# Graph attention kernel: input rows loaded a slot ahead, attention dots and scores placed elsewhere in the slot

**Profile.** The page is one execution under the profiler, slowest core; times in us unless marked ns, Lnnn a source line. Parts: engine busy times, 40 slices in busy tenths (PEclk is TensorE's granted clock), DMA queues, the critical chain, the costliest instruction groups (busy, mean ns, idle before and its releaser), DMA issues.

```text
span 1684.9 us, 34698 instructions
## 1 busy us (share of the span) xinstructions
PE 1557.9 (92%) x10560; PEld 1411.2 (84%) x10560; DVE 1383.2 (82%) x3550; ACT 1210.2 (72%) x2095; POOL 1148.5 (68%) x1553
## 2 busy tenths in 40 slices
PE   3999999999999899999999999989999999999995
PEld 2888888888888888888888888878888888888885
DVE  6688878888888788887887888788888888888874
ACT  5677777777777677667777677667777777777753
POOL 3367767775676666665666566676777787877786
PEclk9899999999999999999999999999999999999998
DMA  6422242223221321122112211221122211221121
GB/s 209 157 88 76 76 137 89 76 85 129 89 76 60 107 86 51 51 69 83 51 52 80 72 51 51 97 80 64 51 82 81 90 64 65 87 101 63 64 64 51
DMA packets 72940, 137.13 MB, mean 81 GB/s; under 512 B 7216, under 2 KB 44976, under 8 KB 72752
## 3 DMA queue, kind: packets, MB, share of 16 engines
q1 hardware_dynamic: 72752, 134.90, 23.7%
HBM read 101.33 MB, written 33.55 MB: 80 GB/s over the span
## 4 chain that ended last, share of the span: by engine, by line
DVE 36%; PE 30%; issue 24%; POOL 4%; ACT 3%; DMA 1%; DVEq 1%; POOLq 0%; ACTq 0%; SPq 0%
PE ps_hid L771 10%; PE ps_acc L838 10%; DVE hid_lo L997 6%; PE ps_turn L785 5%; DVE dot_junk L900 5%; DVE h L981 4%; DVE dot_junk L903 3%; DVE score L916 3%; PE ps_turn L850 3%; DVE stats L958 3%; DVE mv L962 2%; POOL rstd L456 2%; ACT hid_hi L682 2%; DVE h L975 2%; DVE ps_acc L975 2%
## 5 line engine op out<-in xcount | busy, mean ns | idle before, releaser
L838 PE MATMUL ps_acc<-w_hi,hid_hi 128*128 128x256 f32 x1536 | 449.2, 292 | 66.4 <-DVE h L981 56.9
L838 PE MATMUL ps_acc<-w_hi,hid_lo 128*128 128x256 f32 x1536 | 434.3, 283 | 0.0
L838 PE MATMUL ps_acc<-w_lo,hid_hi 128*128 128x256 f32 x1536 | 434.3, 283 | 0.0
L675 ACT ACTIVATE hid<-ps_hid,b_col 128x512 f32<-128x512 f32 x384 | 263.1, 685 | 166.6 <-PE ps_hid L771 164.8
L838 PEld LDWEIGHTS ps_acc<-w_hi,hid_hi 128*128 128x128 f32 x1536 | 291.3, 190 | 81.2 <-DVE h L981 66.6
L771 PE MATMUL ps_hid<-ht_hi,w_hi 128*128 128x512 f32 x768 | 315.8, 411 | 0.0
L454 POOL TENSOR_TENSOR var<-mv,eps_t 128x2 f32<-128x2 f32 x224 | 70.1, 313 | 358.2 <-DVE mv L962 358.0
L771 PE MATMUL ps_hid<-ht_hi,w_lo 128*128 128x512 f32 x768 | 305.1, 397 | 0.0
L771 PE MATMUL ps_hid<-ht_lo,w_hi 128*128 128x512 f32 x768 | 304.6, 397 | 0.0
L997 DVE TENSOR_TENSOR hid_lo<-hid,hid_hi 128x512 fp32r<-128x512 f32 x288 | 263.3, 915 | 48.4 <-ACT hid_hi L682 48.1
L838 PEld LDWEIGHTS ps_acc<-w_lo,hid_hi 128*128 128x128 f32 x1536 | 292.1, 190 | 0.0
(11 more groups left out here) (75 smaller groups left out, 3497.3 us busy)
## 6 DMA issues: line engine op xcount, KB each, us to landing
adj_t<-in_adj SPq DMA_DIRECT2D x16, 1024.0 KB, 6.9
x_mid<-x_new SPq DMA_DIRECT2D x32, 512.0 KB, 3.0
no_edge<-masks SPq DMA_DIRECT2D x32, 512.0 KB, 4.7
x_t<-x_mid SPq DMA_DIRECT2D x32, 512.0 KB, 4.2
x_res<-x_mid SPq DMA_DIRECT2D x32, 512.0 KB, 5.2
x_t<-in_x SPq DMA_DIRECT2D x16, 512.0 KB, 6.3
masks<-no_edge SPq DMA_DIRECT2D x16, 512.0 KB, 3.0
x_res<-in_x SPq DMA_DIRECT2D x16, 512.0 KB, 7.3
```

The lines of the kernel that those rows point to most:

```text
L675: nc.scalar.activation(hid[:, k % G_RING, :], ps_hid[k % F1_BANKS][:, :], ACT.Gelu, bias=b1_col[:, u.layer, k:k + 1]).then_inc(hid_set, st ...
L838: mm = nc.tensor.matmul(ps_acc[pair][:, half * D:(half + 1) * D], g[:, k, cols], w[:, k, :], start=(n == 0), stop=(n == len(terms) - 1))
```

**Old kernel.**

| | before |
|---|---|
| median of 3 runs | 1687.68 us |
| profiled execution, its own time | 1686.65 us |
| span in the profile | 1684.9 us |
| TensorE (PE) busy | 1557.9 us, 92% |
| VectorE (DVE) busy | 1383.2 us, 82% |
| ScalarE (ACT) busy | 1210.2 us, 72% |
| GpSimd (POOL) busy | 1148.5 us, 68% |
| granted TensorE clock, mean | 0.989 of full speed |

**Task.**

```python
# x: (16, 512, 256) f32, adj: (16, 512, 512) int32; three layers, D = 256, hidden width 1024
mask = adj.astype(float32) + eye(512) > 0
h0 = x
for l in range(3):
    si = x @ attn_w[l, :256]
    sj = x @ attn_w[l, 256:]
    scores = si[:, :, None] + sj[:, None, :] + attn_b[l]
    scores = where(scores >= 0, scores, 0.2 * scores)
    scores = where(mask, scores, -inf)
    attn = softmax(scores, axis=-1)
    agg = einsum('bij,bjd->bid', attn, x)
    h = layernorm(x + agg, g1[l], beta1[l])
    ff = gelu(h @ W1[l] + b1[l], approximate=False) @ W2[l] + b2[l]
    x = layernorm(h + ff, g2[l], beta2[l])
return layernorm(h0 + x)          # no gain and no offset
```

**Patch.** The rows of a unit are loaded one slot earlier, into one of two buffers of `x_t`, and a slot gets a further unit `n`, the one behind `w`. On VectorE the dots of tiles 0 to 2 of `n` are placed at the slot's end, behind `h_lo`, and the dots of tile 3 of `w` after chunk 1; they stood after chunks 1 and 2. The scores stand at chunks 4, 4, 5 and 6 with the shifts behind the last; the last one and the shifts stood behind the residual of the second pair. TensorE spreads s_j at chunk 3 instead of 6. ScalarE does its leaky step ahead of the split of `x`. GpSimd scales the first two rows of `prev` ahead of the first norm's reciprocal root. The probabilities are written over the scores, and `prob` is gone.

```diff
@@ -57,6 +57,9 @@
         return self.at >= n * UNIT
+
+    def loads_of_parity(self):
+        return self.at // (2 * UNIT) + 1
@@ -120,7 +123,7 @@
         no_edge = sb("no_edge", [P, NT, N], BF16)
-        x_t = sb("x_t", [P, NT, D])
+        x_t = sb("x_t", [P, 2, NT, D])
         x_hi = sb("x_hi", [P, NT, D], F32R)
@@ -130,7 +133,6 @@
         score = sb("score", [P, NT, N])
-        prob = sb("prob", [P, NT, N])
         denom = sb("denom", [P, NT])
@@ -183,7 +185,7 @@
         adj_in = sem("adj_in")
-        x_in = sem("x_in")
+        x_in = [sem("x_in_even"), sem("x_in_odd")]
         x_res_in = sem("x_res_in")
@@ -274,8 +276,8 @@
-            for i in range(-2, L * B + 2):
-                slot(unit(i - 2), unit(i - 1), unit(i), unit(i + 1), unit(i + 2))
+            for i in range(-3, L * B + 2):
+                slot(unit(i - 2), unit(i - 1), unit(i), unit(i + 1), unit(i + 2), unit(i + 3))
@@ -305,17 +307,22 @@
                     sp.wait_ge(stored, layer_before)
-                    sp.dma_start(tile[:, :, :].rearrange("p t d -> p (t d)"), source).then_inc(signal, 16)
+                    sp.dma_start(tile.rearrange("p t d -> p (t d)"), source).then_inc(signal, 16)
                 else:
-                    sp.dma_start(tile[:, :, :], source).then_inc(signal, 16)
-
-            def load_prepare(u):
+                    sp.dma_start(tile, source).then_inc(signal, 16)
+
+            def load_rows(u):
+
                 source, layer_before = source_of_x(u)
+                if u.has_before(2):
+                    sp.wait_ge(dotted, u.at - UNIT)
+                    sp.wait_ge(x_lo_set, u.at - UNIT)
+                load_x(x_t[:, u.parity], source, layer_before, x_in[u.parity])
+
+            def load_mask(u):
                 at = u.at
...
                     adj_source = node_rows(adj_rows, u.graph16 * (N // UNIT))
-                    if u.is_first():
-                        load_x(x_t, source, layer_before, x_in)
                     if u.has_before():
@@ -328,11 +335,6 @@
                         .then_inc(masked, 16)
-                if u.has_before():
-
-                    sp.wait_ge(dotted, at)
-                    sp.wait_ge(x_lo_set, at)
-                    load_x(x_t, source, layer_before, x_in)
@@ -348,7 +350,7 @@
                     sp.wait_ge(y1_set, at)
-                load_x(x_res, source, layer_before, x_res_in)
+                load_x(x_res[:, :, :], source, layer_before, x_res_in)
@@ -392,17 +394,18 @@
             sp.dma_start(attn_b_bc[:, :], attn_b.partition_broadcast(P)).then_inc(attn_in[0], 16)
-            load_prepare(Unit(0, 0, 0, B))
+            load_rows(Unit(0, 0, 0, B))
+            load_mask(Unit(0, 0, 0, B))
             load_weights(0)
...
-            def slot(old, prev, u, v, w):
+            def slot(old, prev, u, v, w, n):
                 if v and v.first_of_layer() and v.layer > 0:
                     load_weights(2 * v.layer + 1)
-                if w and not w.is_first():
-                    load_prepare(w)
+                if n and not n.is_first():
+                    load_rows(n)
                 if v:
@@ -413,6 +416,8 @@
                     store_mask(w)
+                if n and not n.is_first():
+                    load_mask(n)
                 if prev and last(prev):
@@ -445,7 +450,7 @@
                 pool.wait_ge(x_hi_set, u.at + UNIT)
-                tt(x_lo[:, :, :], x_t[:, :, :], x_hi[:, :, :], ALU.subtract).then_inc(x_lo_set, UNIT)
+                tt(x_lo[:, :, :], x_t[:, u.parity], x_hi[:, :, :], ALU.subtract).then_inc(x_lo_set, UNIT)
@@ -564,6 +569,8 @@
                     add_b2(u)
+                if prev:
+                    scale_rows(prev, 0)
                 if old and last(old):
@@ -573,11 +580,9 @@
                 if prev:
-                    scale_rows(prev, 0)
+                    shift_rows(prev, 0)
                 if v:
                     rstd_of(v.at, 1, moments1, mv1, var1, rstd1, rstd1_set, 4)
-                if prev:
-                    shift_rows(prev, 0)
                 if v and v.first_of_layer() and v.layer > 0:
@@ -630,19 +635,18 @@
                 if u.has_before():
-                    act.wait_ge(turned, u.at)
                     act.wait_ge(recip_set, u.at)
...
                     act.wait_ge(leaked, u.at + steps(t + 1, NT))
-                    nc.scalar.activation(prob[:, t, :], score[:, t, :], ACT.Exp, bias=shift[:, t:t + 1],
+                    nc.scalar.activation(score[:, t, :], score[:, t, :], ACT.Exp, bias=shift[:, t:t + 1],
                                          accum_out=denom[:, t:t + 1]).then_inc(prob_set, steps(1, NT))
...
             def split_x(u):
-                act.wait_ge(x_in, u.at + UNIT)
+                act.wait_ge(x_in[u.parity], u.loads_of_parity() * UNIT)
                 if u.has_before():
                     act.wait_ge(agg_done, u.at)
-                nc.scalar.activation(x_hi[:, :, :], x_t[:, :, :], ACT.Copy).then_inc(x_hi_set, UNIT)
+                nc.scalar.activation(x_hi[:, :, :], x_t[:, u.parity], ACT.Copy).then_inc(x_hi_set, UNIT)
@@ -737,8 +741,8 @@
                 if w:
+                    leaky(w)
                     split_x(w)
-                    leaky(w)
                 if u and old and last(old):
@@ -783,7 +787,7 @@
                     mm = nc.tensor.transpose(ps_turn[jt % 2][:, it * P:(it + 1) * P],
-                                             prob[:, it, jt * P:(jt + 1) * P], ident[:, :])
+                                             score[:, it, jt * P:(jt + 1) * P], ident[:, :])
                 mm.then_inc(turned, steps(1, NT))
@@ -867,7 +871,7 @@
                             aggregate(v, t)
-                    if w and k == 6:
+                    if w and k == 3:
                         spread_sj(w)
@@ -891,16 +895,16 @@
                         dve.wait_ge(attn_in[u.layer], 16 if u.layer else 32)
-                    dve.wait_ge(x_in, u.at + UNIT)
+                    dve.wait_ge(x_in[u.parity], u.loads_of_parity() * UNIT)
                     if u.has_before():
...
                     dve.wait_ge(dotted, u.at + steps(2 * t - 2, 2 * NT))
-                v_.tensor_tensor_reduce(dot_junk[:, 2 * t % 4, :], x_t[:, t, :], attn_w_bc[:, u.layer, 0, :],
+                v_.tensor_tensor_reduce(dot_junk[:, 2 * t % 4, :], x_t[:, u.parity, t, :], attn_w_bc[:, u.layer, 0, :],
                                         1.0, attn_b_bc[:, u.layer:u.layer + 1], ALU.mult, ALU.add,
                                         s_i[:, t:t + 1]).then_inc(dotted, steps(1, 2 * NT))
-                v_.tensor_tensor_reduce(dot_junk[:, (2 * t + 1) % 4, :], x_t[:, t, :], attn_w_bc[:, u.layer, 1, :],
+                v_.tensor_tensor_reduce(dot_junk[:, (2 * t + 1) % 4, :], x_t[:, u.parity, t, :], attn_w_bc[:, u.layer, 1, :],
                                         1.0, 0.0, ALU.mult, ALU.add,
@@ -910,7 +914,7 @@
                         dve.wait_ge(masked, u.at + UNIT)
-                        dve.wait_ge(prob_set, u.at)
+                        dve.wait_ge(turned, u.at)
                 if u.is_first():
@@ -1050,7 +1054,7 @@
                     third_norm(prev, 1)
-                if not u and not w:
+                if not u and not w and not n:
                     return
@@ -1067,23 +1071,25 @@
                         moments(prev.at, 1, y2_set, y2_row, stats2, mv2, moments2)
-                    if w and k in (1, 2):
-                        dots(w, 2 * k - 2)
-                        dots(w, 2 * k - 1)
+                    if w and k == 1:
+                        dots(w, NT - 1)
                     if u and old and last(old) and k == 2:
...
                         moments(v.at, 0, y1_set, y1_row, stats1, mv1, moments1)
-                    if w and FT - NT <= k < FT - 1:
-                        scores(w, k - (FT - NT))
+                    if w and k == 4:
+                        scores(w, 0)
+                        scores(w, 1)
+                    if w and k == 5:
+                        scores(w, 2)
+                    if w and k == 6:
+                        scores(w, 3)
+                        shifts(w)
                 if v:
...
                     moments(v.at, 1, y1_set, y1_row, stats1, mv1, moments1)
-                if w:
-                    scores(w, NT - 1)
-                    shifts(w)
                 if w and w.is_first():
@@ -1092,6 +1098,9 @@
                     h_lo(v, 1)
+                if n:
+                    for t in range(NT - 1):
+                        dots(n, t)
                 if prev and last(prev):
...
```

**Effect.** Slower: a run takes 5.1% more time than it did.

The changed kernel takes 1773.24 us, the median of four runs (1771.27 to 1776.6), against 1687.6 us: a ratio of 1.0509, with a 95% interval of 1.0491 to 1.0528. It is 5.1% slower, 85.6 us.

The account below looks back on a forecast made before the run. TensorE was taken to bound the kernel. With 0.5 us gained and 1.1 us added, h comes 0.6 us later in each of 46 slots, 28 us in all: 1715 us, range 1660 to 1732 us.

Parts of the forecast that it names:

- the loss by the scores: VectorE, before the second pair's residual: last scores (0.67 us) and shifts (about 0.4 us) leave GpSimd's shadow, adding 1.1 us a slot.
- the gain by the dots: VectorE, path to the second pair's residual: removing three tiles' dots (2.25 us) brings only 0.5 us forward; the rest becomes waiting.
- the low parts there should therefore stay slow: VectorE, hidden layer's last chunks: with GpSimd's row operations moved beside them, low parts stay as slow as the 1.22 us row.
- a delay of that high part: ScalarE, high part of chunk 3: spreading s_j ahead of chunk 4 on TensorE delays it further; no size given.
- the forecast 0.6 us: First norm's output h: 0.5 us gained against 1.1 us added, so h comes 0.6 us later in each of 46 slots.
- its forecast to the other side: VectorE, chunks 3 and 6: low parts run undisturbed, h comes 0.6 us earlier, 1660 us; chance of faster by over 0.2%: 0.26.
- The dots at the slot's end: VectorE, slot's end: the moved dots, 2.25 us, barely fit into its 2.49 us wait for the transposed probabilities.

**Why the prediction was wrong.**

The prediction gave 1715 us, slower, with a range of 1660 to 1732 us; the kernel took 1773.24 us, against 1687.6 us before. The direction held, and of its two mechanisms the loss by the scores held and the gain by the dots did not. A third, the largest, was missing.

**The main cause.** The new order of two calls on GpSimd, the scaling and the shifting of the second norm's first two rows, each put ahead of a reciprocal root of the first norm, costs about half of the loss. With them done earlier, GpSimd reaches the low part of x (the input rows less their high part), one instruction of 2.5 us, at the moment in which VectorE writes the first pair of h, the rows that come out of the first norm. VectorE's two operations there take 3.0 us where they took 1.8 us, and TensorE waits ahead of the transposition of h: 54.6 us in all, 18.1 us before. This is shown from both sides. The low part of x held until h is written, and nothing else changed, brings the changed kernel from 1773.2 to 1725.9 us; the new order of the two calls alone, put into the kernel before, brings it from 1687.9 to 1728.4 us. The Trainium skill says, in SBUF — State Buffer, sections "SBUF: two separate sides" and "Who interferes with whom", that a VectorE instruction with two inputs in SBUF and a GpSimd instruction that reads SBUF exclude each other, and that whichever comes first keeps the way for its whole length. By that rule the trace agrees: the operations that began at 896.59 ended at 899.58, 0.68 us after the low part of x (896.35 to 898.90), while the same operation with one of its inputs in PSUM took 0.87 us for two with GpSimd's row operations beside it.

**The step that failed.** The prediction said that GpSimd's row operations move into the stretch of the hidden layer's last chunks, and that the low parts there should therefore stay slow; its sum has no term for GpSimd. It followed GpSimd to where the work went and not to what came up in its place: what stood behind the moved calls came 1.8 us earlier, counted from the row operations ahead of it, and one of these instructions was long. The missing term is 21 us in each of the first two layers, of sixteen slots each (a slot is one round of all engines, some 33 us). With the low part of x held, so without that term, the kernel took 1725.9 us, inside the range.

**The dots' gain, put at 0.5 us a slot: not there.** The prediction said that 0.5 us of the moved dots comes forward, up to the point where ScalarE has the high part of chunk 3 (of the hidden layer's eight), and that the rest becomes a wait. VectorE did stand, 3.75 us in the slot read, one of the second layer. But the high part came 0.43 us later, 17.43 us into the slot against 17.00 us (medians of the first two layers), and VectorE began the low part at 17.53 us against 17.52 us. The prediction had named a delay of that high part, by TensorE's earlier spread of s_j, and put no number to it. No run moved the spread alone.

**The scores and shifts ahead of the residual, put at 1.1 us a slot: right.** The prediction said that they had stood in the shadow of GpSimd's reciprocal root and now push back the second pair's residual (the addition ahead of the first norm), which h hangs on. With them alone back in their places VectorE reached that residual 25.10 us into the slot, against 26.11 us in the changed kernel, and the first two layers took 15.4 and 16.1 us less, 1.0 us a unit. The delay reached TensorE as a wait for the hidden layer's low parts, which fell with it from 31.5 to 2.0 us, and not as a longer wait of the second product for h, which stayed at 57 us.

**Luck in the size.** In the slot read the residual began 0.59 us later, which looks like the forecast 0.6 us; over all slots of these layers the median is 0.80 us, 25.31 to 26.11. It is the 1.0 us of the scores and shifts less 0.2 us, and these 0.2 us are not the earlier start that the prediction counted on: the low part of chunk 3 took 1.01 us where it had taken 1.22 us. The low part of chunk 6 fell from 1.57 to 0.96 us as well, by the move of the scores, and is within the 1.0 us. So the low parts did not stay slow, as the prediction had them, and in part ran undisturbed, as its forecast to the other side had them.

**The dots at the slot's end: right in two layers, wrong in the third.** It said that they fit, barely, into VectorE's wait for the transposed probabilities. In the second layer they do, and the low parts of the probabilities begin 5.25 us into the slot before and after. In the third layer, which the prediction counted like the others, GpSimd's low part of x comes later and meets the dots, and the last norm's moments follow them; TensorE waits 21.1 us in all for the low parts of the probabilities, against 2.9 us. With the dots and the spread back in that layer alone the kernel took 1762.3 us, 11 us less.

**The sum.** Of some 85 us, in the first two layers about 43 us are GpSimd's meeting with h and 31 us the scores and shifts, by what their undoing gave back; together that is more than the 56 us these layers lost, because the rest of the change, with the hold, gains there. In the third layer 11 us of 26 us are the dots and the spread; the other 16 us were not taken apart. With the other three edits undone as well (the low part of x held, the scores and shifts back, the input's load put back ahead of the mask's) that layer fell by another 19.5 us, to 508.8 us, and the new order of GpSimd's calls alone had gained it 3.7 us, to 508.9 us, in the kernel before: so none of its loss is left. With all four undone the kernel took 1668.3 us, 1.2% less than before. So the change has a gain in it, which its other parts hid. How much of that gain is due to the dots, how much to the earlier row loads, and how much to the hold that keeps GpSimd away from h, no run separates.

**What to carry to other kernels.**

When work on one engine is moved forward, the prediction has to follow that engine past the moved work, to the next long instruction, and ask what will run beside it then. Where a long instruction of GpSimd falls on VectorE's operations on the critical path, a semaphore that holds it until they are through can pay, even if it could begin earlier: here it gave back 47.3 us. And what holds in one layer's slot must be checked in every layer whose slot differs, here the one with the last norm and its own load in the queue. A single slot can mislead too: the one read here began its residual 0.2 us later than the median.

**What the runs showed of the hardware that was not expected.**

The two operations that write the first pair of h took 0.87 us with GpSimd idle, 1.83 us beside its row operations of about 0.9 us each, and 2.99 us beside one instruction of 2.55 us: the length of the GpSimd instruction counts, and not only its share of the time. A dot of 0.48 us took 1.86 us when it fell on the same instruction.

A load that could have started is late when it stands in a queue behind one that waits. With the scores and shifts put back alone, GpSimd stood up to 5.6 us, 50.0 us in all, for the load of the kernel's input, because the load ahead of it waited for VectorE's scores. TensorE in its turn waited up to 5.3 us, and around the end of the long ones, 3.7 us and more, its granted clock fell to 1.2 GHz (0.50) for 3.4 or 6.8 us, so that in the third layer, where all of this lies, its own work grew by as much as its waits, 14 us each.
